# Sorting tokens for three mixtures of experts by gathered rows instead of scattered ones, with matmuls on constants ahead of each normalisation's transposes

## The edit

Scatter before and gather after are exchanged. The place of each pair is turned into its inverse: VectorE builds one-hot tiles in bf16 of each pair's row within its slot (`rows`) and of its slot times the token's number (`parts`), and `top * NT` matmuls sum them to the token that each slot row holds. GpSimd then gathers one slot at a time from a DRAM copy of the normalised rows, and scatters each slot's outputs as it is done, in token order, padding rows to spare places. Plain loads bring the outputs back in two halves. The zeroed DRAM tensor goes. Rows are transposed in groups of one or two slots, not four. The weights of slot n are asked for once `up` of slot n - 4 is done, where four at once, not eight, start. The matmuls for the ranks have bf16 operands. TensorE runs 10 matmuls on constants after the new products, and 7 at the start of every `norm` with a transpose.

```diff
 def norm(...):  # tensor engine
+    moving = self.identb[:, :].unsqueeze(1).to_broadcast([P, 4, P])
+    for _ in range(7):
+        pe.matmul(self.bank(7), self.identb[:, :], moving, start=True, stop=True)
     for t in range(NT):
         pe.wait_ge(s_norm, t + 1)
...
 def moe(...):  # sync engine
+    for k in range(top):
+        sp.dma_start(kept_as[:, :, k, :], self.nrm[:, :, :]).then_inc(s_kept, 16)
     sp.wait_ge(s_owner, 1)
-    for n in range(R):
-        fetch(n)
-    sp.wait_ge(s_scattered, 16 * top * NT)
-    for g in range(NG):
-        sp.dma_start(xg[:, 4 * g:4 * g + 4, :], tall[:, 4 * g:4 * g + 4, :]).then_inc(s_sorted[g], 16)
     for n in range(NS):
-        sp.wait_ge(s_out, n + 1)
-        if n + R < NS:
-            fetch(n + R)
-        sp.dma_start(back[:, n, :], ys[:, n, :]).then_inc(s_stored, 16)
+        if n >= AHEAD:                       # AHEAD = 4
+            sp.wait_ge(s_up, n - AHEAD + 1)
+        if n >= R:                           # R = 8
+            sp.wait_ge(s_out, n - R + 1)
+        fetch(n)
+    sp.wait_ge(s_scattered, 16 * NS)
+    for h in range(2):
+        ts = slice(h * NT // 2, (h + 1) * NT // 2)
+        sp.dma_start(yg[:, ts, :, :], outputs_as[:, ts, :, :]).then_inc(s_back[h], 16)
...
 # gpsimd
-    pool.wait_ge(s_index, 1)
-    for k in range(top):
-        for t in range(NT):
-            pool.indirect_dma_start(self.sorted_rows, ..., self.nrm[:, t, :], None).then_inc(s_scattered, 16)
-    pool.wait_ge(s_stored, 16 * NS)
-    for t in range(NT):
-        for k in range(top):
-            pool.indirect_dma_start(yg[:, k * NT + t, :], None, self.output_rows[0:NS * P, :], ...)
+    pool.wait_ge(s_kept, 16 * top)
+    pool.wait_ge(s_take, 1)
+    for n in range(NS):
+        pool.indirect_dma_start(xg[:, n, :], None, kept, ...take[:, n:n + 1]...).then_inc(s_sorted[n], 16)
+    pool.wait_ge(s_put, 1)
+    for n in range(NS):
+        pool.wait_ge(s_out, n + 1)
+        pool.indirect_dma_start(outputs, ...put[:, n:n + 1]..., ys[:, n, :], None).then_inc(s_scattered, 16)
...
 # tensor engine
+    for j in range(J):                       # J = top * NT
+        if j % 4 == 0:
+            pe.wait_ge(s_rows, j // 4 + 2)
+        last = pe.matmul(finds, rows[:, j, :], parts[:, j, :, :], start=j == 0, stop=j == J - 1)
+    last.then_inc(s_found, 1)
+    stay_warm(10)                            # 10 matmuls of 128 x 512, bf16
...
 # vector engine, after place
+    reached = place >= limits                # [P, J, NS + 1]
+    slots = sum(reached)
+    inside = reached[0:NS] - reached[1:NS + 1]
+    row = place - P * slots
+    parts = inside * w["parts"]              # [P, J, 2, NS] bf16
+    for j in range(0, J, 4):
+        rows[:, j:j + 4, :] = w["below"] == row[:, j:j + 4]      # bf16
+    found = finds ; source = P * top * found[0] + found[1] ; take = source (to U32)
+    spare = (found[0] == 0) * w["spare"] ; target = source + spare ; put = target (to U32)
```

More of the change, by code:

```diff
@@ L177, in stage_arrays @@
     out["inner_misc"] = {**inner_tables, "nf": spread(g("L1_xattn_nf"))}
-    out["L1_ffn"] = {"Wr": g("L1_ffn_Wr").T}
+    out["L1_ffn"] = {"Wr": g("L1_ffn_Wr").T, **sorting_arrays(2)}
     out["L1_experts"] = [{"Wg": g("L1_ffn_Wg")[e].T, "Wu": g("L1_ffn_Wu")[e].T, "Wd": tiles(g("L1_ffn_Wd")[e].T)}
@@ L201, in stage_arrays, with sorting_arrays @@
     return out
+def sorting_arrays(top):
+    p, n = np.arange(P), B * S * top // P + E - 1
+    at = [np.broadcast_to((tile + 1.0, top * p + choice - top * P)[a], P) for choice in range(top) for tile in range(NT) for a in range(2)]
+    return {"below": np.tile(np.arange(P) - P, (P, 1)), "parts": np.stack(at, 1), "spare": (top * NT + np.arange(n))[None] * P + p[:, None]}
 def layout_of(arrays):
@@ L2395, in moe @@
         where, width = self.where[stage]
+        J = top * NT
         NS = B * S * top // P + E - 1
-        R, UB, HB = 8, 2 if gated else 3, 3
-        NG = (NS + 3) // 4
+        R, AHEAD, UB, HB = 8, 4, 2 if gated else 3, 3
+        groups = [(0, 1), (1, 1)] + [(n, min(2, NS - n)) for n in range(2, NS, 2)]
+        group_of = [g for g, (_, k) in enumerate(groups) for _ in range(k)]
         with self.weights(layer + "_ffn") as w, ExitStack() as on_chip:
@@ L2402, in moe @@
             packs = [Pack(buf, where) for buf in ring]
-            xg, xT = sb("sorted", [P, NG * 4, D]), sb("sortedT", [P, NG * CH])
+            xg, xT = sb("sorted", [P, NS, D]), sb("sortedT", [P, NS * P])
             hT, ys = sb("hidden", [P, HB, CH]), sb("outputs", [P, NS, D])
             relu = sb("relu", [P, 2, CH]) if gated else None
-            yg = sb("gathered", [P, top * NT, D])
+            yg = sb("gathered", [P, NT, top, D])
             lg, best, which = sb("logits", [P, NT, E]), sb("best", [P, NT, 8]), sb("which", [P, NT, 8], U32)
             whf, ex, total, z = sb("whichf", [P, NT, 8]), sb("ex", [P, NT, E]), sb("total", [P, NT]), sb("z", [P, NT])
-            gate, hot, hots = sb("gate", [P, top, NT]), sb("hot", [P, top, NT, E]), sb("hots", [P, NT + 1, E])
-            ones, limits, earlier = sb("ones", [P, P]), sb("limits", [P, 8]), sb("earlier", [P, E, E])
+            gate, hot, hots = sb("gate", [P, top, NT]), sb("hot", [P, top, NT, E]), sb("hots", [P, NT + 1, E], BF16)
+            up_to, ones, limits, earlier = sb("up_to", [P, P], BF16), sb("ones", [P, P], BF16), sb("limits", [P, NS + 1]), sb("earlier", [P, E, E])
             over, count, before, offset = sb("over", [P, E, 8]), sb("count", [P, E]), sb("sum_of", [P, E, E]), sb("offset", [P, E])
-            spot, spots, place = sb("spot", [P, NT, E]), sb("spots", [P, top, NT, E]), sb("place", [P, top, NT])
-            index, past = sb("index", [P, top * NT], U32), sb("past", [1, NG * 4, E])
-            owner, owners = sb("owner", [1, NG * 4]), sb("owners", [1, NG * 4], I32)
+            spot, spots, place = sb("spot", [P, NT, E]), sb("spots", [P, top, NT, E]), sb("place", [P, J])
+            reached, inside = sb("reached", [P, J, NS + 1]), sb("inside", [P, J, NS])
+            slots, row = sb("slots", [P, J]), sb("row", [P, J])
+            rows, parts = sb("rows", [P, J, P], BF16), sb("parts", [P, J, 2, NS], BF16)
+            found, source, spare, target = sb("found", [P, 2, NS]), sb("source", [P, NS]), sb("spare", [P, NS]), sb("target", [P, NS])
+            take, put = sb("take", [P, NS], U32), sb("put", [P, NS], U32)
+            past, owner, owners = sb("past", [1, NS, E]), sb("owner", [1, NS]), sb("owners", [1, NS], I32)
             self.norm(self.x, self.nrm, self.xT, load=(w,))
@@ L2417, in moe @@
             s_ones, s_logits, s_chain, s_sub, s_exp = ph.sem("ones"), ph.sem("logits"), ph.sem("chain"), ph.sem("sub"), ph.sem("exp")
-            s_hot, s_ranks, s_index, s_owner = ph.sem("hot"), ph.sem("ranks"), ph.sem("index"), ph.sem("owner")
-            s_scattered, s_stored = ph.sem("scattered"), ph.sem("stored")
+            s_hot, s_ranks, s_owner = ph.sem("hot"), ph.sem("ranks"), ph.sem("owner")
+            s_rows, s_found, s_take, s_put = ph.sem("rows"), ph.sem("found"), ph.sem("take"), ph.sem("put")
+            s_kept, s_scattered = ph.sem("normalised_rows_kept"), ph.sem("scattered")
             s_ring = [ph.sem("expert_loaded") for _ in range(R)]
[L2421 to L2425, removed]
+            s_sorted = [ph.sem("row_gathered") for _ in range(NS)]
+            s_back = [ph.sem("outputs_loaded") for _ in range(2)]
+            s_turn, s_turned, s_up, s_relu, s_hid, s_down, s_out = (
+                ph.sem(n) for n in ("turn", "turned", "up", "relu", "hidden", "down", "out"))
+            kept = self.normal_rows[0:B * S * top, :]
+            kept_as = kept.rearrange("(t p k) d -> p t k d", p=P, k=top)
+            outputs = self.output_rows[0:(J + NS) * P, :]
+            outputs_as = self.output_rows[0:J * P, :].rearrange("(t p k) d -> p t k d", p=P, k=top)
             logits = self.bank(7)[:, 0:NT * E].rearrange("p (t e) -> p t e", e=E)
             ranks = self.bank(7)[:, NT * E:(2 * NT + 1) * E].rearrange("p (t e) -> p t e", e=E)
+            finds = self.bank(6)[:, 0:2 * NS]
             per = 2 if gated else 1
@@ L2473, in _ @@
                     last.then_inc(s_logits, 1)
-                    pe.wait_ge(s_ones, 2)
+                    pe.wait_ge(s_ones, 3)
                     pe.wait_ge(s_hot, 1)
-                    pe.matmul(ranks, self.c["causal_one"], hots[:, :, :], start=True, stop=False)
+                    pe.matmul(ranks, up_to[:, :], hots[:, :, :], start=True, stop=False)
                     for t in range(NT):
@@ L2511, in _ @@
                     turn(0)
+                    turns = 1
                     for n in range(NS + 2):
-                        if n % 4 == 1 and n // 4 + 1 < NG:
-                            turn(n // 4 + 1)
                         if n < NS:
                             up(n)
+                        if turns < len(groups) and groups[turns][0] <= n + 1:
+                            turn(turns)
```

(72 more changed lines are left out.)

66 lines of the change are left out of this document (26 added, 40 removed).

## The program it belongs to

```python
# for L1, L2, L3: xn = layernorm(x), T = 1024 tokens, E = 8
probs = softmax(xn @ router)            # T x 8
w, ids = top_k(probs, K)                # K = 2, 1, 2 ; w normalised when K = 2
for e in range(8):
    # L1: h = relu(xn @ Wg[e].T) * (xn @ Wu[e].T);  y = h @ Wd[e].T
    # L2, L3: h = gelu(xn @ W1[e] + b1[e]);         y = h @ W2[e] + b2[e]
    out += weight_of_expert_e_for_each_token * y
x = x + out
```

## The kernel as it stood

| what | value |
|---|---|
| time, median of 3 runs (range) | 1876.12 us (1874.89 to 1878.45) |
| the profiled execution, its own time | 1872.1 us |
| its span in the profile | 1870.3 us |
| mean granted TensorE clock | 0.851 of full speed |
| PE busy | 1323.3 us (71%) |
| DVE busy | 1096.1 us (59%) |
| ACT busy | 773.3 us (41%) |
| POOL busy | 265.7 us (14%) |
| scatters of rows (`sorted_rows`) on POOL | 40, median 962 ns |
| gathers of rows (`gathered`) on POOL | 40, median 947 ns |
| VectorE idle until gathered rows had landed | 48.7 us |

### Its profile

The page is one execution under the profiler, slowest core; times in us unless marked ns, Lnnn a source line. Parts: engine busy times, 40 slices in busy tenths (PEclk is TensorE's granted clock), DMA queues, the critical chain, the costliest instruction groups (busy, mean ns, idle before and its releaser), DMA issues. The chain is left out here.

```text
span 1870.3 us, 26019 instructions
## 1 busy us (share of the span) xinstructions
PE 1323.3 (71%) x9400; PEld 890.9 (48%) x9400; DVE 1096.1 (59%) x2160; ACT 773.3 (41%) x1675; POOL 265.7 (14%) x249
## 2 busy tenths in 40 slices
PE   4655787498878887988798827758875466777563
PEld 3422444255445544654465426735533454446563
DVE  3667574687558756875687541257666226858312
ACT  2232264186528553754575402237544136122032
POOL 1111025310020003000200031120010120010123
PEclk9887777799889999999999957969988578988777
DMA  3000000100010001000000027500000340100173
GB/s 141 10 13 1 12 1 1 53 1 1 1 35 1 1 1 35 1 1 18 18 1 1 18 78 237 172 19 2 11 1 1 135 136 0 48 1 1 35 256 125
DMA packets 40631, 75.84 MB, mean 41 GB/s; under 512 B 5057, under 2 KB 27329, under 8 KB 40129
## 3 DMA queue, kind: packets, MB, share of 16 engines
q1 hardware_dynamic: 37952, 68.95, 10.9%
q0 software_dynamic: 2560, 5.25, 0.9%
HBM read 65.46 MB, written 8.72 MB: 40 GB/s over the span
## 5 line engine op out<-in xcount | busy, mean ns | idle before, releaser
L2132 ACT ACTIVATE region<-ps,nmax 128x256 f32<-128x256 f32 (+1 forms) x512 | 172.7, 434 | 36.8 <-DVE nmax L2338 35.8
L2338 DVE TENSOR_REDUCE nmax<-ps 128x4 f32<-128x512 f32 (+1 forms) x128 | 121.6, 954 | 46.7 <-PE ps L1804 46.3
L466 PE MATMUL ps<-constants,nrm 128*128 128x128 f32 x88 | 27.1, 461 | 120.0 <-DVE nrm L448 99.8
L2297 DVE COPY turned_probs<-ps 128x512 f32<-128x512 f32 x160 | 106.3, 681 | 5.8 <-PE ps L1816 5.8
L1816 PE MATMUL ps<-constants,region 128*128 128x128 f32 x768 | 109.1, 276 | 0.6 <-ACT region L2132 0.6
L2182 POOL TENSOR_TENSOR rstd<-var,constants 128x4 f32<-128x4 f32 x24 | 24.2, 1009 | 597.6 <-DVE var L2249 597.6
L1816 PEld LDWEIGHTS ps<-constants,region 128*128 128x128 f32 x768 | 91.4, 142 | 15.1 <-DVE turned_probs L2297 2.1
L2497 PE MATMUL ps<-sortedT,expert 128*128 128x128 f32 x672 | 91.5, 289 | 2.3 <-DVE sortedT L2619 1.6
L459 POOL TENSOR_TENSOR rstd<-var,constants 128x4 f32<-128x4 f32 x30 | 31.9, 1065 | 427.2 <-DVE var L439 365.8
L2497 PEld LDWEIGHTS ps<-sortedT,expert 128*128 128x128 f32 x672 | 86.1, 205 | 3.7 <-DVE sortedT L2619 2.4
L1802 PE MATMUL ps<-Kx,Qs 128*128 128x512 f32 x192 | 80.4, 475 | 5.0 <-ACT Qs L2056 3.2
(11 more groups left out here) (394 smaller groups left out, 3297.3 us busy)
## 6 DMA issues: line engine op xcount, KB each, us to landing
expert<-in_L_experts SPq DMA_DIRECT2D x38, 578.0 KB, 5.6
expert<-in_L_experts SPq DMA_DIRECT2D x23, 768.0 KB, 7.0
sorted<-sorted_rows SPq DMA_DIRECT2D x16, 256.0 KB, 4.5
output_rows<-outputs SPq DMA_DIRECT2D x61, 64.0 KB, 4.3
w_attn<-in_inner_attn SPq DMA_DIRECT2D x10, 385.5 KB, 3.6
w_L_xattn<-in_L_xattn SPq DMA_DIRECT2D x2, 1056.0 KB, 6.3
selections<-in_selections SPq DMA_DIRECT2D x1, 1856.0 KB, 10.6
w_ffn<-in_inner_ffn SPq DMA_DIRECT2D x4, 384.5 KB, 4.2
```

The source lines that it names most:

```text
L466: pe.transpose(self.ps[:, t * P:(t + 1) * P], dst[:, t, :], self.c["ident"]).then_inc(s_turn, 1)
L2132: act.activation(pr[:, n % 3, 0:q + 1, j, :], heads4(n)[:, j, :, :], ACT.Exp, bias=nmax[:, n % 4, j:j + 1]).then_inc(s_exp, 1)
L2297: dve.tensor_copy(pT[:, slot_of["probs", n, kb], :, :], self.bank(4 + m % 2)).then_inc(s_taken4["dve"], 1)
L2338: dve.tensor_reduce(nmax[:, n % 4, :], heads4(n), AX.XY, ALU.max, negate=True).then_inc(s_max, 1)
```

## Forecast, written ahead of the run

In a mixture the kernel before was taken to be bound by chains, not by busy engines. Mixtures 56, normalisations 15, warm start 4 and zeroed tensor 1 sum to 76 us saved, so 1800 us, range 1770 to 1836.

## Timing with the edit

The kernel now needs 3.7% less time.

The changed kernel takes 1805.35 us (median of 4 runs, 1800.53 to 1809.20) against 1875.51 us for the kernel before on the same chip: a ratio of 0.9625, with a 95% interval of 0.9596 to 0.9655. The profiled execution took 1803.86 us, with a span of 1801.9 us against 1870.3.

A forecast was written before the change was run, and what follows sets the result against it.

The forecast's parts named there:

- The way in: Start of L3's mixture: inverse 6.5 us, then one gather of 1.2 us and a landing near 2.2; about 13 of 26 us go.
- The ranks: Rank products in a mixture: bf16 operands save another 2.5 of their 3.3 us.
- The way out: End of L3's mixture: one scatter, its landing, a 1 MB load and half the additions take 14 us; 10 saved.
- The slots: L3's slots: 46 GpSimd transfers (55 us) against 46 us of slots, and little DMA slack with weights four ahead, cost 5 us.
- the strongest way to lose: All 61 slots: late weights stretch each by 1.4 us, 85 us come back, 1885 us; chance of slower overall 0.03.
- GpSimd's pace: L3's slots: GpSimd issues 46 transfers (55 us) where the slots take 46 us; part of the 5 us added.
- The normalisations: Transposes and next products in 11 norms: at full clock, 1 to 2 us each, 15 us in all.
- The warm start of the slots: Start of the mixtures' slots: a warm start gives 4 us more.
- The zeroed tensor: Start of the kernel: without the zeroed tensor it gains 1 us.
- the mixtures: L1, L2 and L3 together: 24, 11 and 21 us saved, 56 in the sum.

## Review

### Why the prediction was right in its sum, and where its terms were off

The prediction was 1800 us, and the measured time is 1805.35. The main cause of the 70 us is the one that it gave: in each mixture TensorE had waited for sixteen (L2: eight) indirect transfers in a row ahead of the slots, and VectorE for as many behind them, and the change leaves one of each exposed. In the traces the way in got 39.0 us shorter over the three mixtures and the way out 25.4 us; 15.8 us were given back inside the slots. Each way was also put back alone. With the old way out the kernel took 1839.54 us, with the old way in 1837.97 us, 34 and 33 us more by the medians. Of these the traces show 27.3 us at the three ends, and for the way in 26 us in the mixtures (35.8 less 9.5 that the slots gained) and 4.7 more in the stretch where the tensor that belongs to it is zeroed. The rest is within what single profiles vary by.

**The way in: right in its size, with the landing put too low.** Expected were about 6.5 us for the inverse and one gather with its landing of 2.2 us, 13 us saved in a mixture of two choices. From the places to the indices the traces show 6.7 to 6.9 us in L1 and L3, and 14.4 and 15.0 saved. The first gather's landing took 5.2, 5.9 and 3.2 us in L1, L2 and L3, where later gathers of L3 landed in 2.5 us. In each mixture it came within 0.2 us of the landing of the fourth load of weights, which had been issued before it or, in L2, with it. That the early loads hold up the very rows that the slots wait for is read from these times; no run left the four loads out.

**The ranks: right.** Products of one-hot rows in bf16 were to save 2.5 us; the stretch of these products fell from about 4.3 to 0.9, 3.5 us in each mixture. No run changed the ranks alone; the figure is the length of that stretch in the traces.

**The way out: right in its sum.** Expected were 14 us after the last output and 10 saved; the traces show 13.6 us from the last matmul, and 10.3 and 10.6 saved in L1 and L3. One piece was wrong: half of the additions were expected behind the load, and in L3 all sixteen stand there, 6.2 us from the landing at 1791.66 to 1797.84.

**The slots: right that they would lose, wrong in how it is spread.** 5 us were set against L3, and less against L1, for lack of slack on the DMA engines and on GpSimd. The slots lost 0.6 us in L1, whose slots compute for 2.8 us each, 6.3 in L2 and 8.9 in L3. The larger part is weights. The wait that the change removes was also the time in which eight slots' weights came in. Before, all eight had landed before the first slot of L3; after, four. The profile shows the DMA engines busy to 0.90 to 0.98 in the slots from then on, and TensorE waiting 2.6 us for one slot's weights, which took 9.2 us to land (at 1761.67) where the median is 5.4. The engines had been about as busy in those slots before the change (0.91 to 0.95), without a pause of TensorE; what was gone was the stock of weights that had come in ahead. With the weights after the eighth slot left out, the slots of L3 fell from 52.1 to 46.7 us and those of L2 from 34.9 to 30.5, with every row transfer in place. The size is less certain than the cause: the kernels that load their weights as the changed one does showed 49.7 to 52.7 us for L3 and 33.3 to 35.3 for L2, so it is about 3 us at the least in either. The prediction had named late weights as the strongest way to lose, 1.4 us in each of the 61 slots; the slots lost 15.8 us in all, 0.26 us each. The Trainium skill ("DMA: Bandwidth & Descriptors", "Issuing engines are not separate DMA queues") says that transfers started by the sync and by the GpSimd engine run on the same 16 DMA engines and interleave; the traces agree, for in L3 the first gathered rows landed in 3.2 us behind four loads of weights and in 5.9 us behind eight. In L2 it took 5.9 us behind four and 5.6 behind eight, where the gather was issued with the fourth load; in L3 it was issued 2.8 us after it. Asking for eight at once brought no gain that the intervals separate: 1803.75 us, a ratio of 0.9603 against 0.9625. What remains over the old 43.2 us of L3, 3.5 us, stands in the trace at the start: against the kernel before, L3 was 3.3 us behind when slot 8 began, and 8.8 when slot 16 began. The first slots are transposed one by one at half clock, each behind a copy of its own. With the old way in and these small groups kept it was still there (46.1 us); no run changed the groups alone, so this share is read from the chain and not shown by a run.

GpSimd's pace was expected to limit L3 as well. In the changed kernel it falls behind from slot 0, whose output waits from 1739.3 to 1754.2 us for the last gather to be issued, but it has caught up by slot 15, so it costs almost nothing at the end. It became a limit only when the weights were left out, where it took back 2.6 us.

**The normalisations: the step that failed.** The prediction said that if the transposes and the next products ran at full clock, 11 normalisations would give 1 to 2 us each, 15 in all. In L3 the clock did stay up: with seven matmuls on constants in the gap, the granted clock over the transposes is 1.00 (2.4 GHz). It had been 0.64 in the window read, as a mean: it fell to half 0.4 us after the first transpose had begun. Over all normalisations the median transpose takes 332 ns, not 463; but in seven of the eleven the mean granted clock over the transposes was still only 0.52 to 0.89. Without the seven matmuls the kernel took 1810.78 us, about 5 us more, with intervals that touch (0.9635 to 0.9668 against 0.9596 to 0.9655). The expected gain needs TensorE to set the pace, and it does not: each transpose waits for the tile that VectorE has just normalised. The transposes' own durations fell from 40.6 to 33.6 us in all, but the eleven stretches from first to last transpose only from 27.2 to 26.3 us, 0.9 us together; in L3 it is 2.3 us instead of 2.5. In L3 the clock then fell back at 1708.5 us, half a microsecond into the router's products, and these took 3.2 us where they had taken 3.6. Single profiles cannot size the remaining gain: outside the mixtures the kernel without the seven matmuls took 1548.8 us, and five kernels that have them, and no zeroed tensor, 1540.8 to 1555.0.

**The warm start of the slots: it failed too.** 4 us were expected of the ten matmuls behind the inverse. Without them the ratio is the same, 0.9625. In L3 the granted clock stayed at half from 1708.5 to 1739.2 us, through these ten matmuls and the first slots; without the ten it came up sooner, 4.7 us after the first slot's matmuls had begun instead of 9.7. The first rows were waited for in any case. After the wait of 2.6 us for weights at 1759.2 the clock fell again, from 1763.1 to 1766.5; with the later weights left out there was no such wait, and it stayed at 1.00 through the slots from 1735 us on. The Trainium skill ("TensorE: Matmul & The Clock Gate", "HAM oscillation — how this bites in real kernels") describes a wait for DMA after which the next burst of matmuls begins cold. The trace agrees in part: the clock fell after the wait, but 1.3 us into the next burst, so the `up` matmuls right behind the wait took 1.13 us, and those of the next slot 1.92 us, where a slot otherwise took 1.06.

**The zeroed tensor: mis-sized.** It was put at 1 us. The stretch up to the second normalisation fell from 56.2 to 52.4 us. Without the seven matmuls it was 54.1, so 2.1 of these 3.8 us are the zeroing by that comparison; with the zeroing put back beside the new normalisations it was 57.1, 4.7 us more. It is 2 to 5 us, from one profile each.

The errors nearly cancel: some 10 us less than expected from the normalisations and 4 from the warm start, against some 4 more than expected from the mixtures (59.8 against 56) and 1 to 4 more from the zeroing. So the mechanism of the mixtures was right, and it is partly luck that the sum came within 6 us.

### What to carry to other kernels

A wait that is taken away may have hidden something else, here the loading of eight slots' weights: before counting it as gain, ask what was moved during it and whether the rest of the stage has room for that. Prefetches that start early can also hold up the small transfer that everything waits for: here the first gathered rows landed only when the fourth load of weights did. A row of small indirect transfers costs by its issue, about 1.25 us each here, so it belongs beside compute and not in front of it or behind it. A faster clock is worth something only for work that its own engine paces; look at what each matmul waits for before counting its shorter duration.

### What the runs showed of the hardware

- One indirect transfer of 128 rows of 512 bytes kept GpSimd for 0.94 to 0.97 us (the first of a row a little longer), and the next usually followed 0.3 us later, whether it gathered or scattered. A gather's landing took 2.5 us at the least and 8.8 us at most in L3's slots (median 4.6), beside loads of weights.
- Ten matmuls of 128 x 512 in bf16, together 4.4 us right behind sixteen small products, did not raise the clock in L3; it came up 9.7 us after the first slot's matmuls had begun. In the kernel with the old way out, with the same ten matmuls, it came up in L3 1.5 us before the first slot's matmuls. In L1 it rose as the same ten ended, at 1111.2 us, and had fallen again, at 1114.6, when the first slot began.
- The same code in the same place, between the second and third transposed normalisation, took from 141.6 to 150.4 us in six profiles of kernels that differ elsewhere, and the slots of L3 49.7 to 52.1 us in three kernels whose slots have the same code. A difference of a few microseconds between two single profiles of such a stretch proves nothing.
